# Two-layer cross-attention kernel: the setup reordered, the first pair's queries split on VectorE

**Trace summary.** How to read it: one execution, slowest core, us unless ns; L and a number is a source line. 1 busy time by engine, 2 the same in 40 slices (tenths; PEclk the granted TensorE clock), 3 DMA queues, 4 the chain that set the end, 5 groups by cost and what they waited for, 6 DMA issues and landing times.

```text
span 223.9 us, 4455 instructions
## 1 busy us (share of the span) xinstructions
PE 188.1 (84%) x1545; PEld 135.6 (61%) x1545; DVE 165.5 (74%) x485; ACT 126.0 (56%) x262; POOL 82.7 (37%) x104
## 2 busy tenths in 40 slices
PE   1189777996995589949999899699999799999995
PEld 0157554563574357729587688268855487578764
DVE  6745849799749992999898947988449864488643
ACT  2013786985596728819987795025990169712320
POOL 7234799895627783138503521113000110001000
PEclk9999999998899956976999999969999969999999
DMA  5842513223213233702210131001200000000000
GB/s 140 229 146 72 110 50 79 54 51 78 53 50 81 55 83 106 255 4 57 61 32 7 38 81 26 0 0 40 61 3 0 4 2 25 2 1 3 25 0 23
DMA packets 21954, 12.25 MB, mean 55 GB/s; under 512 B 3100, under 2 KB 21308, under 8 KB 21932
## 3 DMA queue, kind: packets, MB, share of 16 engines
q1 hardware_dynamic: 19996, 10.99, 18.1%
q10 hardware_dynamic: 1936, 0.98, 1.8%
HBM read 4.98 MB, written 0.54 MB: 25 GB/s over the span
## 4 chain that ended last, share of the span: by engine, by line
PE 58%; DVE 23%; ACT 5%; issue 4%; DMA 4%; ACTq 2%; SPq 1%; POOL 1%; DVEq 0%
PE bank L462 12%; PE bank L491 9%; PE bank L405 6%; PE bank L367 5%; DVE mx L946 4%; DVE es L937 4%; PE bank L343 3%; PE bank L431 3%; DMA pt<-in_v 3%; DVE mx L942 3%; PE bank L394 2%; PE bank L441 2%; ACTq L206 2%; PE bank L349 2%; PE bank L478 2%
## 5 line engine op out<-in xcount | busy, mean ns | idle before, releaser
L1776 POOL TENSOR_TENSOR es<-es,mx 128x512 f32<-128x512 f32 x32 | 32.9, 1042 | 12.9 <-DVE mx L942 12.7
L1754 POOL TENSOR_TENSOR rstd<-ve,half 128x2 f32<-128x2 f32 x16 | 11.2, 701 | 62.2 <-DVE ve L922 61.7
L1510 ACT ACTIVATE gth<-bank 128x256 f32<-128x256 f32 (+1 forms) x36 | 13.0, 382 | 28.8 <-PE bank L462 15.0
L937 DVE TENSOR_TENSOR es<-bank,biasq 128x512 f32<-128x512 f32 x32 | 20.6, 678 | 9.0 <-PE bank L359 9.0
L946 DVE TENSOR_REDUCE mx<-bank 128x4 f32<-128x512 f32 x32 | 20.8, 678 | 7.4 <-PE bank L377 7.4
L1454 ACT ACTIVATE pt<-bank 128x512 f32<-128x512 f32 x32 | 18.7, 601 | 12.6 <-PE bank L367 12.4
L405 PE MATMUL bank<-pt,va 128*32 128x128 f32 x512 | 25.1, 291 | 0.7 <-ACT pt L1454 0.5
L367 PE MATMUL bank<-ident,es 128*128 128x128 f32 x128 | 21.0, 299 | 4.1 <-ACT es L1448 1.8
L491 PE MATMUL bank<-wd,hT 128*128 128x128 f32 x128 | 22.6, 308 | 1.3 <-DVE hT L1063 1.0
L462 PE MATMUL bank<-xT,wg 128*128 128x256 f32 (+1 forms) x72 | 23.3, 405 | 0.2 <-ACT combT L1499 0.2
L1448 ACT ACTIVATE es<-es 128x512 f32<-128x512 f32 x32 | 20.1, 638 | 2.8 <-POOL es L1776 2.8
(11 more groups left out here) (133 smaller groups left out, 368.7 us busy)
## 6 DMA issues: line engine op xcount, KB each, us to landing
k0st<-k0p SPq DMA_DIRECT2D x24, 64.0 KB, 2.5
k1st<-k1p SPq DMA_DIRECT2D x48, 32.0 KB
q1st<-q1p SPq DMA_DIRECT2D x24, 64.0 KB, 2.5
q0st<-q0p SPq DMA_DIRECT2D x42, 32.0 KB
biasq<-rel_bias_scratch SPq DMA_DIRECT2D x2, 512.0 KB, 4.6
wu<-in_wu SPq DMA_DIRECT2D x1, 544.0 KB, 3.4
wg<-in_wg SPq DMA_DIRECT2D x1, 544.0 KB, 4.3
x<-in_x SPq DMA_DIRECT2D x4, 128.0 KB, 6.3
```

The lines of the kernel that those rows point to most:

```text
L937: free(dve.tensor_tensor(es[:, b, 4 * c:4 * c + 4], src[:].rearrange("p (h k) -> p h k", h=4), biasq[:, 4 * c:4 * c + 4], ALU.add), f"S0.{ ...
L1510: act.activation(gth[0:rows, n % 3], src[0:rows, 0:TOK], ACT.Silu).then_inc(nth("gth", n), 1)
L1776: pool.tensor_tensor(es[:, b, h], es[:, b, h], mx[:, 0, p, b, h].unsqueeze(2).broadcast_to([128, 4, SEQ]), ALU.subtract).then_inc(nth(f"le ...
```

**Old kernel.**

- time, median of 2 (lowest, highest): 228.03 us (224.73, 231.32)
- the profiled execution: time / span: 225.75 us / 223.9 us
- busy: TensorE, VectorE, ScalarE, GpSimd: 188.1, 165.5, 126.0, 82.7 us (84, 74, 56, 37%)
- mean granted TensorE clock: 0.939
- chain that ended last: TensorE 58%, VectorE 23%, ScalarE 5%, DMA 4%
- `biasq` loads: two of 512 KB: 4.6 us from issue to landing
- `k0st` stack transfers, 64 KB: 2.5 us from issue to landing

**Reference program.**

```python
x = x + _L0_xattn_ref(_layernorm(x), ctx, ctx, mask, Wq, bq, Wk, bk, Wv, bv, Wo, bo, rpe_table)
x = x + _L0_ffn_ref(_layernorm(x), U1, V1, b1, U2, V2, b2)           # (x U1) V1 -> gelu -> (. U2) V2
x = x + _L1_xattn_ref(_layernorm(x), ctx, ctx, ...)                  # 16 heads of 8, no bias
x = x + _L1_ffn_ref(_layernorm(x), gate_w, w_gate, w_up, w_down, ...)  # 16 experts, top 8, plus a shared one

# _L0_xattn_ref
energy = einsum('bhqd,bhkd->bhqk', Q, K) / sqrt(8) + rpe_table[bucket].transpose(2, 0, 1)[None]
energy = where(mask, finfo.min, energy)
out = softmax(energy) @ V  ->  @ Wo + bo
```

**Modification.**

- SyncE's queue starts with the loads of `x` of pair 0; `wqk` moves to ScalarE's queue as its third load; the other weights are loaded later, behind the first pairs' evictions.
- The first pair's query split is done by VectorE instead of ScalarE and GpSimd, into a zero-padded source `q0z` (in the space of `es`). One transfer of 16 rows per product then writes both halves, 6 transfers instead of 12, and `q0st[0]` isn't cleared.
- `biasq` is loaded and masked in four parts of four heads with a semaphore each, and `add_bias` waits for its own part.
- On TensorE the value bias, the feed-forward weights, the value rows and the front of pairs 2 and 3 come after the first scores.
- The later lists of all engines are ordered anew as well; the bank numbers of TensorE's fills change with them.

```diff
+        q0z = es[:, 0, 0:6].rearrange("p h k -> p (h k)").bitcast(BF16).rearrange("p (n hh t) -> p n hh t", n=3, hh=2)
@@ load_bias
-        def load_bias(q):
+        def load_bias(q, c):
             new(q, "stored", 16) and q.wait_ge(sem("stored"), 16)
-            for i in range(2):
-                src = bass.AP(tensor=rel_d.tensor, offset=HALF * i * (REL + 1),
-                              ap=[[1, SEQ], [REL + 1, HALF], [1, SEQ]])
-                load(q, biasq[:, HALF * i:HALF * (i + 1), :], src, "biasq_in")
+            src = bass.AP(tensor=rel_d.tensor, offset=4 * c * (REL + 1), ap=[[1, SEQ], [REL + 1, 4], [1, SEQ]])
+            load(q, biasq[:, 4 * c:4 * c + 4, :], src, f"biasq{c}_in")
@@ new
+        def stack_first(q, part):
+            if part == 0:
+                freed(q, "q0.0")
+            else:
+                new(q, "q0z", part) and q.wait_ge(sem("q0z"), part)
+            for n in range(PRODS):
+                if Q_PART[n] == part:
+                    r = 2 * DK * n
+                    load(q, q0st[0][r:r + 2 * DK], q0z[:, part], "q0st0_in")
@@ VectorE, new
+            def clear_first():
+                dve.memset(q0z, 0.0).then_inc(nth("q0z_clear", 0), 1)
+            def first_queries():
+                ...
+                dve.tensor_scalar(whole["q0"][0][:], src[:, 0:TOK], -SCALE, bqs[:, 0:1], ALU.mult, ALU.add)
+                for hh in range(2):
+                    h = slice(64 * hh, 64 * hh + 64)
+                    ins = dve.tensor_scalar(q0z[h, 0, hh], src[h, 0:TOK], -SCALE, bqs[h, 0:1], ALU.mult, ALU.add)
+                free(ins, "q0.0")
+            # first_queries_rest, _middle, _last: two half-height operations each
@@ TensorE's list
             rel_bias(0)
-            value_bias_out(1)
-            ffn_weights(1, 2)
-            front_turned(0, 3)
-            ffn_weights(2, 4)
-            project("q0", 0, 5)
-            project("k0", 0, 6)
-            front_turned(1, 7)
-            value_rows(0, 0, 0)
-            ...
+            front_turned(0, 1)
+            project("q0", 0, 2)
+            project("k0", 0, 3)
+            project("k1", 0, 4)
+            front_turned(1, 5)
+            project("q0", 1, 6)
+            project("k0", 1, 7)
+            project("k1", 1, 0)
+            scores0(0, 0, 0, 1)
             ...
@@ VectorE's list
-            clear_q0(0)
-            clear_q0(1)
-            mask_values()
-            clear_k1(0)
+            clear_first()
             variance(0, 0)
             rel_rows()
+            normalize(0, 0)
+            mask_values()
+            cast_ident()
+            first_queries()
             variance(0, 1)
-            normalize(0, 0)
+            first_queries_rest()
+            first_queries_middle()
+            normalize(0, 1)
+            first_queries_last()
+            clear_q0()
+            clear_pads()
+            clear_k1(0)
+            clear_k1(1)
+            mask_bias(0)
+            add_bias(0, 0, 0)
             ...
@@ SyncE's list
+            load_x(sp, 0)
             load_rel(sp)
-            load_x(sp, 0)
             load_ident(sp)
-            load_wqk(sp)
             load_x(sp, 1)
+            store_rel(sp)
             load_ctx(sp, 1)
-            load_x(sp, 2)
-            ...
-            load_bias(sp)
-            stack(sp, "q0", 0, 0, (0,))
+            stack_first(sp, 0)
             stack(sp, "k0", 0, 0)
-            stack(sp, "q0", 1, 0, (0,))
             stack(sp, "k0", 1, 0)
             stack(sp, "k0", 2, 0)
+            load_bias(sp, 0)
+            ...
```

More of the change, by code:

```diff
@@ L290, in stack @@
             else:
-                new(q, f"{j}_{('mid', 'split')[part - 1]}", p + 1) and q.wait_ge(sem(f"{j}_{('mid', 'split')[part - 1]}"), p + 1)
+                new(q, f"{j}_{('mid', 'split')[part - 1]}", turn(j, p) + 1) and q.wait_ge(sem(f"{j}_{('mid', 'split')[part - 1]}"), turn(j, p) + 1)
             if part == 0 and p >= 2:
@@ new lines, in _ @@
+            scores0(0, 1, 0, 5)
+            scores0(0, 1, 1, 6)
+            scores0(0, 1, 2, 7)
+            scores0(0, 1, 3, 1)
+            weights_turned(0, 0, 0, 2)
+            value_rows(0, 0, 2)
+            value_rows(0, 1, 3)
+            weights_turned(0, 0, 1, 2)
+            value_bias_out(3)
+            values(0, 0, 0, 0, 4)
+            ffn_weights(1, 2)
+            weights_turned(0, 0, 2, 5)
+            values(0, 0, 0, 1)
+            weights_turned(0, 0, 3, 6)
+            value_rows(1, 0, 7)
@@ new lines, in _ @@
+            values(0, 0, 0, 2)
+            weights_turned(0, 1, 0, 5)
+            values(0, 0, 0, 3)
+            scores0(1, 0, 0, 1)
+            scores0(1, 0, 1, 6)
+            scores0(1, 0, 2, 7)
+            weights_turned(0, 1, 1, 3)
+            values(0, 0, 1, 0, 5)
+            scores0(1, 0, 3, 4)
+            weights_turned(0, 1, 2, 3)
+            values(0, 0, 1, 1)
+            scores0(1, 1, 0, 1)
+            weights_turned(0, 1, 3, 6)
+            values(0, 0, 1, 2)
+            front_turned(2, 3)
@@ new lines, in _ @@
+            value_rows(2, 1, 4)
+            ffn_weights(2, 1)
+            tokens_turned(1, 0, 3)
+            weights_turned(1, 0, 2, 5)
+            weights_turned(1, 0, 3, 6)
+            ffn_up(0, 0, 4)
+            ffn_up(0, 1, 2)
+            values(0, 1, 0, 2)
+            weights_turned(1, 1, 0, 3)
+            weights_turned(1, 1, 1, 1)
+            values(0, 1, 0, 3)
+            project("k1", 2, 5)
+            ffn_down(0, 0, 6)
+            front_turned(3, 7)
+            ffn_down(0, 1)
@@ new lines, in _ @@
+            values(0, 1, 1, 0, 4)
+            values(0, 1, 1, 1)
+            scores0(2, 0, 0, 2)
+            weights_turned(1, 1, 2, 0)
+            weights_turned(1, 1, 3, 3)
+            project("q0", 3, 1)
+            scores0(2, 0, 1, 6)
+            values(0, 1, 1, 2)
+            scores0(2, 0, 2, 7)
+            scores0(2, 0, 3, 0)
+            tokens_turned(2, 0, 2)
+            values(0, 1, 1, 3)
+            scores0(2, 1, 0, 3)
+            scores0(2, 1, 1, 1)
+            project("q1", 0, 2)
@@ new lines, in _ @@
+            project("k0", 3, 6)
+            scores0(2, 1, 2, 4)
+            weights_turned(2, 0, 0, 2)
+            attention_out(0, 1, 7)
+            scores0(2, 1, 3, 6)
+            weights_turned(2, 0, 1, 0)
+            values(0, 2, 0, 0, 2)
+            value_rows(3, 0, 7)
+            values(0, 2, 0, 1)
+            value_rows(3, 1, 0)
+            gate_turned(7)
+            project("k1", 3, 3)
+            weights_turned(2, 0, 2, 1)
+            tokens_turned(1, 1, 0)
+            weights_turned(2, 0, 3, 7)
@@ new lines, in _ @@
+            scores1(0, 1, 3, 6)
+            weights_turned(2, 1, 0, 4)
+            ffn_down(1, 0, 0)
+            ffn_down(1, 1)
+            max_turned(0, 0, 7)
+            weights_turned(2, 1, 1, 1)
+            weights_turned(2, 1, 2, 4)
+            values(0, 2, 1, 0, 6)
+            weights_turned(2, 1, 3, 7)
+            values(0, 2, 1, 1)
+            max_turned(0, 1, 0)
+            scores0(3, 0, 0, 1)
+            scores0(3, 0, 1, 4)
+            values(0, 2, 1, 2)
+            scores0(3, 0, 2, 7)
@@ new lines, in _ @@
+            scores0(3, 0, 3, 2)
+            values(0, 2, 1, 3)
+            scores1_turned(0, 0, 0, 0)
+            scores1_turned(0, 0, 1, 1)
+            scores1_turned(0, 0, 2, 5)
+            scores1_turned(0, 0, 3, 4)
+            scores0(3, 1, 0, 7)
+            scores0(3, 1, 1, 0)
+            scores0(3, 1, 2, 2)
+            scores0(3, 1, 3, 1)
+            tokens_turned(2, 1, 5)
+            scores1_turned(0, 1, 0, 4)
+            scores1_turned(0, 1, 1, 7)
+            scores1_turned(0, 1, 2, 5)
@@ L680, in _ @@
+            project("q1", 1, 0)
+            scores1_turned(0, 1, 3, 2)
+            values(1, 0, 1, 0, 4)
+            values(1, 0, 0, 0, 7)
             values(1, 0, 1, 1)
-            scores1(1, 0, 0, 6)
             values(1, 0, 0, 1)
+            values(1, 0, 1, 2)
             values(1, 0, 0, 2)
+            values(1, 0, 1, 3)
+            values(1, 0, 0, 3)
+            weights_turned(3, 0, 0, 1)
+            attention_out(0, 2, 5)
+            values(0, 3, 0, 0, 0)
+            weights_turned(3, 0, 1, 6)
@@ L684, in _ @@
+            weights_turned(3, 0, 2, 2)
+            values(0, 3, 0, 1)
+            weights_turned(3, 0, 3, 1)
+            values(0, 3, 0, 2)
+            tokens_turned(1, 2, 5)
+            values(0, 3, 0, 3)
+            weights_turned(3, 1, 0, 6)
+            ffn_up(2, 0, 2)
+            scores1(1, 0, 0, 1)
+            weights_turned(3, 1, 1, 4)
             scores1(1, 0, 1, 5)
-            values(1, 0, 1, 2)
+            values(0, 3, 1, 0, 7)
             scores1(1, 0, 2, 6)
-            scores1(1, 0, 3, 3)
@@ L756, in _ @@
-            spread(0, 1, 7)
-            scores1(2, 1, 1, 6)
-            down(0, 0, 2)
-            tokens_turned(2, 3, 7)
+            scores1(2, 0, 0, 6)
+            scores1(2, 0, 1, 3)
```

(264 more changed lines are left out.)

909 lines of the change are left out of this document (338 added, 571 removed).

**Effect.** Change in run time: -4.6%.

The changed kernel takes 214.72 us (median of 11, 212.63 to 221.15), the one before 228.89 us (median of 10, 224.11 to 231.32). The ratio is 0.954, 95% interval 0.950 to 0.958: about 10.4 us of 224.7 gained. Both medians also hold slower executions, most of them with a lower mean clock; the ratio leaves those out, and with them the difference would look larger (14.2 us between the medians).

What follows compares the result with a forecast made beforehand. The prediction took a chain, not an engine, to bound the kernel around the change. The first bias add comes 12 to 13 us earlier, displaced work leaves 6 to 7, so 225.7 us becomes about 219, range 213 to 225.

Steps and rivals of the forecast that it cites:

- a gain of 6 to 7 us: Whole kernel: of the first bias add's 12 to 13 us lead, 6 to 7 us stay, giving about 219 us.
- the first bias add starts near 19 us: Setup: with the first pair's tokens landing first, the first bias add starts some 12 to 13 us earlier than 31.65 us.
- nine stack transfers: Setup, SyncE's queue: transfers for q0 and k0 leave at 0.66 us each after the first split at about 9, hence about 15.
- a landing: Setup: 2.5 us for the stack transfers to land after about 15 us, with each bias quarter coming behind them.
- Most of that is not kept: Work displaced from the front costs about 6 us on VectorE, more on TensorE, where VectorE was busy 14.51 of 15 us.
- The query split: VectorE in the busy stretch: the split adds about 1.5 us, while the memset of one stack (1.76) goes.
- two weight products of 2 us: TensorE's start before the change: products of 2.07 and 2.00 us stand ahead of the first transposes, waiting for late loads.
- Later TensorE is the limit, which keeps an earlier arrival: After the softmax stretch: TensorE, busy 20.00 of 20 us with unchanged total work, carries the earlier arrival to the end.
- a lower clock only as the way to lose: Softmax stretch and TensorE's later queue: waits eat the lead, lower clock runs longer, ending at 229 us; slower 0.06.

**Why the prediction came out as it did.**

**The direction and the range were right, the place of the gain was wrong.** Forecast were 219 us and a gain of 6 to 7 us, all from a shorter setup; measured are 214.7 us and about 10.4 us. The main cause of the outcome is the new order of the lists behind the setup: with the old setup and only the new lists the kernel took 218.4 us, span 216.0, which is 7.9 of the 11.7 us of span (and 6.7 us below the mean of 225.1 us that the kernel before took on that chip). The new setup on top makes the other 3.8. So the setup, the only source of gain in the sum, brought a good half of what the sum gave it, and the number fell into the range partly by luck, through a gain that the sum didn't hold.

**The step that failed first: "the first bias add starts near 19 us".** It starts at 25.24 us, and the second, which had to wait for its own quarter of the bias, at 31.03 (31.65 was the first before). The sum let the first of nine stack transfers leave at 9 us, took 6 us for the nine and 2.5 for a landing, and put the bias behind them at little cost. The pace was as predicted (nine transfers in 5.9 us), but they began at 11.37 us, since VectorE could start on the first projection only at 9.97 us and the first part of the split took it 1.4 us. The larger error is the landing. The first bias quarter was issued at 17.28 us and could be masked only at 24.51. The `k0st` transfers of the first 36 us took 6.0 us to land in the median, against 2.9 before; a bias quarter of 256 KB took 7.1 to 7.9 us where 512 KB had taken 4.6. The second quarter was moreover issued only at 23.15 us, behind six transfers of the next pair on SyncE's queue.

Between 10 and 32 us the DMA engines' share is 1.02, against 0.40 before: the change packs the zero-padded source (six transfers of 128 KB in place of twelve of 32 KB), the bias, two pairs' stacks and all small weights into the same 20 us. This is the Trainium skill's rule in "DMA: Bandwidth & Descriptors", section "Issuing engines are not separate DMA queues": transfers started by several engines run on the same 16 DMA engines and interleave. The trace agrees: the small weights leave by ScalarE's queue and take 5.0 to 7.1 us, SyncE's stacks and bias quarters 6.0 to 7.9. That the full engines and not something else delay them is read from the trace; no run took load away to test it.

**"Most of that is not kept": right in kind, by another way.** The prediction let the displaced work eat the lead in the softmax stretch. But of the 6.4 us at the first bias add about 5 were gone already at the second, to the load of its bias quarter: 31.03 against about 32.3 us. At pair 0's attention residual the lead was 2.0 us. Only from there to pair 1's attention residual, where the displaced fronts and weight products lie, did the changed kernel need 3.3 us more than before. The query split was priced at 1.5 us on VectorE and took about 4 (between 9.97 and 15.72 us).

**A small misreading.** Of the two weight products of 2 us that the prediction puts ahead of the first transposes in the kernel before, only the first stood there (12.26 us, the transposes follow at 14.25); the second, at 15.30, stood in front of the projections. The forecast doesn't hang on it.

**"Later TensorE is the limit, which keeps an earlier arrival": right, and stronger.** Four memsets put ahead of the changed kernel's front moved its bias adds by 6.2 us and its end by 7.6 us (222.1 against 214.4 us, at the same mean clock of 0.992, two executions). Nothing hides a late front.

**What the prediction did not price at all: the order of the lists behind.** It named a lower clock only as the way to lose. The opposite happened. In the kernel before, the granted clock was at its lower level of 1.2 GHz (0.50) from 78 to 88 us and from about 98 to 105 us. Ahead of each TensorE had waited: in the 2 us from 76 to 78 it worked for 0.37 us (a `k0st` transfer was late, behind six of the second attention's transfers on SyncE's queue), in those from 96 to 98 for 0.48 us (VectorE was splitting the largest scores). Three more low stretches of 3.4 us began at about 54, 146 and 180 us. After the change the clock column shows one, of 3.4 us at 106 us.

What a low stretch costs can be estimated as TensorE's busy time times (1 - clock), added over pieces of 2 us. From 60 us on that is 10.9 us before and 1.7 after; idle time goes from 17.6 to 13.6 us.

That the low clock is a cause and not only a companion was tested: with 23 idle matmuls in those two waits of the kernel before, both stretches ran at full clock and the attention residual of pair 3 came 4.0 us earlier (120.74 against 124.72). The end of that kernel did not follow clearly (ratio 0.993, interval 0.985 to 1.002), because the clock fell again in the expert stage. The same came out when a single transfer was moved so that the wait at 76 us disappeared: 4.1 us earlier in the middle, ratio 0.991 with an interval from 0.973 to 1.010.

The Trainium skill, "TensorE: Matmul & The Clock Gate", section "What's actually happening", says that the array runs at either 1.2 or 2.4 GHz and that the slow state is the one without recent work. The trace agrees for both levels (0.50 and 1.00 in stretches of 2 us).

**How sure the place is.** The time from the feed-forward residual of pair 1 to the last output can be set beside the cost of the low clock in it, estimated as above, one profiled execution each:

| | length, us | cost of the low clock | without it |
|---|---|---|---|
| old order: kernel before | 127.8 | 6.4 | 121.4 |
| old order, one transfer moved | 132.5 | 11.3 | 121.2 |
| old order, 23 idle matmuls | 133.8 | 11.6 | 122.2 |
| old order behind 78 us, new ahead | 135.3 | 14.4 | 120.9 |
| new order: changed kernel | 121.7 | 1.6 | 120.1 |
| new order, front held back | 124.5 | 5.0 | 119.5 |
| new order, old setup | 122.1 | 1.6 | 120.5 |
| new order behind 76 us, old ahead | 121.8 | 1.7 | 120.1 |

So the order of the second half is worth 6.1 us between the profiled executions of the two kernels, and about 4.8 of these go with the low clock; without it the eight differ by 2.7 us at most. Each row is a single execution, and where the clock falls varies between executions, so the larger lengths of the three variants with the old order don't count for the order by themselves. Ahead of that residual 5.6 us are gained, 3.5 of them by the new setup. There the clock doesn't decide: the kernel with the old setup and the new lists lost 8.7 us to the low clock ahead of that residual by the same estimate, the kernel before 6.1, and it was still 2.2 us earlier.

A mean clock therefore says little without the place of the low stretches. The kernel with the new lists alone has 0.943, the kernel before 0.939, and their spans differ by 7.9 us.

**What stays open.** The estimate divides the 6 us of the second half, but no run tested it there: idle matmuls were not tried in the expert stage. The new setup was never run with all of the old lists, so its 3.8 us hold only with the new ones. And the two halves are not independent: the new first third with the old lists behind 78 us took 241.4 us, because two waits of 3.8 and 4.6 us arose at the seam. Which single reordering in the second half matters most was not looked for.

**What to carry to other kernels.**

When a diff reorders the fixed lists of all engines, price the reordering before the visible change: go through TensorE's waits and see whether the clock drops behind them, since the slow matmuls after a short wait can cost more than the wait (here about 4.4 us, half of 8.78 us busy from 78 to 88, behind a wait of 2.5). Before moving work ahead of a bottleneck, add up the DMA share of the stretch that it moves into; landing times from a quiet stretch don't hold in a full one (2.9 us became 6.0). Splitting a load so that the first part can be used early helps only if the next parts do not queue behind other transfers: here the first add came 6.4 us earlier and the second 1.2.

**What the runs showed of the hardware.**

- The kernel before takes 222.83 us at mean clock 0.952, 223.3 to 224.1 at 0.944, 225.3 to 225.8 at 0.939 and 226.40 at 0.924: the same program, and the time follows TensorE's clock. In the changed kernel it does not: 214.65 and 214.72 us at 0.936, 212.63 at 0.960, 214.03 to 216.01 at 0.992. No trace of its executions at 0.936 is on record, so where their low stretches lie isn't known; one way to read it is that a low stretch costs only where TensorE is the limit.
- Removing one low stretch can bring a longer one later: with the two waits filled, the expert stage had about 14 and 10 us at the low clock where the kernel before had 3.4 and 3.4.
- The clock column should not be trusted at the start of a program. Four 128x128 transposes take 0.66 us at clock 1.00 and 1.06 at 0.50 in the kernel before:

```profile
75.35 0.66 PE L367 MATMUL bank<-ident,es 128*128 128x128 f32 x4 [0.60 <-ACT es L1448]
80.40 1.06 PE L367 MATMUL bank<-ident,es 128*128 128x128 f32 x4
```

  In the changed kernel the column says 1.00 throughout, yet the same four take:

```profile
35.57 1.07 PE L390 MATMUL bank<-ident,es 128*128 128x128 f32 x4
39.09 0.66 PE L390 MATMUL bank<-ident,es 128*128 128x128 f32 x4
```

  So up to about 39 us its matmuls have the durations of the low level (the first pair's scores 314 ns in the median, over the whole kernel before 219). In the kernel before two transposes still take 0.69 us at 14.25 us and 0.44 at 24.56, so the change to short durations comes at about 24 us. The mean clock of 0.992 leaves this out, and a setup in which TensorE mostly waits stays at the slow durations for longer.
- VectorE's normalization (128x128, float32) took 487 ns in the mean after and 390 before, with no change to the operation; what runs beside it on other engines changed. The cause was not looked for.
